# A gated cross-attention layer with experts on one core: the weighing of the probabilities one unit later, and a new order of TensorE's groups in a unit

## Chip, core and metric

One core of a Trainium2 chip runs the whole layer in one launch. Its engines are TensorE (PE, with its weight loads shown as PEld), VectorE (DVE), ScalarE (ACT), GpSimd (POOL) and SyncE (SP), which issues most DMAs. The metric is the device time of one execution in microseconds; lower is better.

## What is computed

The input x is 16 sequences of 128 tokens with 256 features, the context 16 times 128 rows of 192. Cut to what matters:

```python
x1  = layernorm(x)
q   = layer_norm(x1, g_norm) @ Wq            # 16 heads of 64
k,v = split(context @ Wkv)                   # with one null key and value in front
p   = softmax(q k^T / 8, masked)
x   = x + tanh(g_xattn) * layer_norm((p @ v) @ Wout, g_out)
h   = layernorm(x)
e   = argmax(softmax(h @ Wr))                # one of 8 experts a token
x   = x + tanh(g_ffn) * p_max * (gelu(h @ W1[e] + b1[e]) @ W2[e] + b2[e])
```

All in fp32; the mask is all ones and the result is 16 x 128 x 256.

## The kernel before

The kernel is written engine by engine: each engine has one program in a fixed order, and semaphores carry every dependence between them. Nothing reorders it; an instruction whose semaphore is late holds up all that stands behind it on its engine.

**Attention** is 32 units. Unit n works on group g = n // 8 (four sequences) and head pair hp = n % 8 (two heads of 64 fill 128 partitions). Work is spread over several units as a pipeline. In unit n TensorE's program (the loop after `turn_rows`, near line 940) was, in this order:

- `score(n)`: two products that lay the mask into ps_s (L766, the *mask products*) and eight for the scores (L773). It needs qT and kT of unit n and that the exponentials of unit n-1 have read ps_s.
- `add_out(n-2)`: twelve *output products* (L795) of the attention output oT with Wout into ps_acc. They need both parts of oT of unit n-2.
- `turn_probs(n-1)`: eight transposes (L813) of the probabilities of unit n-1 into ps_b and ps_c. They need the residual copy of oT of unit n-2 to have read ps_c.
- `project_q(n+1)` (L728, into ps_a) and `project_k(n+1)` (L714, into ps_d).
- `weigh(n-1)`: *weighing*, the product of v with the transposed probabilities into ps_c (L826). It needs both copies of the transposes of unit n-1.
- `project_v`: one unit of v (L738, five products into ps_b), in most units, ahead of its use.
- `side(n)`: one small task through ps_a: transposes of the next group's context or x (units hp 0 to 3), null scores (hp 4), transposes of h2, the normalised rows of the group before (hp 5), the router's logits (hp 6), the router's counts (hp 7). The last group has them at other places, group 0 some fewer.

Unlike the rest, the products of q, K, v and Wout run on pairs of a high and a low part of each operand (`wk_split`, `x_split`, `oT` and so on): ScalarE writes the high part, VectorE or GpSimd the residual.

VectorE's program in unit n (the loop that begins `maxima(n)`, near line 1668): `maxima(n)` (two row maxima L1623, with small operations behind each, the last L1635), `after_maxima(n)`, `take_probs(n-1)` (the two copies of the transposes, L1661), `denominator(n, 0)`, `after_first_denominator(n)`, `take_k(n+1)` (L1277), `after_keys(n)`, `denominator(n, 1)`, `null_probs(n)`, `oT_low(n-1)` (the residual, L1666), its share of v, and the low part of the side task. The functions `after_...` hold the pieces of `router`, the work on the group of sequences before: the layer norm of the attention output, its addition to x, h2 and the expert tables. Which piece stands in which unit is written there by hand: part 1 (L1368) in the fourth unit of a middle group behind the first denominator, part 4 (L1386) in the sixth behind the maxima, part 6 in the eighth, part 7 in the first unit of the group after. The last group has parts 0, 1 and 2 in unit 26, parts 3 and 4 in unit 27, part 6 in unit 29, part 7 and the early expert table in unit 30.

ScalarE in unit n: `exponentials(n, 0)` (four, L1116), `take_q(n+1)` (L1111), `exponentials(n, 1)`, `oT_high(n-1)` (the high part of oT, L1128), the copy of v, the high part of the side task. GpSimd multiplies the probabilities by the reciprocals (L620, once per half), and in unit 2 behind that makes the low parts of the second half of wk (`low_parts`, L590); it also scatters the rows of each group to the experts' lists.

**Units of v.** A unit of v is one sequence and half of the heads. `v_units(n)` says which of them unit n projects; the list of banks `V_BANKS` and the list `V_BY_DVE` say where the first ones land and who copies them.

**Experts.** Behind the last unit come 20 tiles of 128 tokens, each with the weights of one expert read by DMA, 16 and 8 groups of products (L999, L1009). The tables of the tail depend on the router's work on the last group.

```python
V_BY_DVE = ((0, 0, 1), (0, 0, 3), (0, 1, 1))
def turn_probs(n):      # its wait that matters here
    if n > 0:
        pe.wait_ge(oT_low_ready, n)
```

## Time and profile before

| | |
|---|---|
| median of 3 runs | 511.39 us (509.7 to 513.33) |
| the profiled execution | 510.8 us, of which the profile's span is 509.0 |
| TensorE busy in the span | 466.8 us (92%), its weight loads 400.2 |
| VectorE, ScalarE, GpSimd busy | 311.1, 229.2, 143.7 us |
| mean granted clock of TensorE | 0.98 of full speed |
| attention's units | from 20.84 us (scores of unit 0) to about 350 us |

The span is what the profiler recorded between the first and the last instruction; the profiled execution's own time is 1.8 us longer. TensorE is the busiest engine by far, but a share is an average over stages: set-up to about 20 us, the units, and the experts from about 350 us. A busy TensorE includes products at either level of its clock. Rows of the timeline give the start and length in us, engine, line, operation, what is written and read, the count, and in brackets the idle time of the engine before it with what ended it.

### The profile page before, as it was taken

The numbers are of one execution on the slowest core, as the hardware profiler recorded it, in microseconds if no ns is written. First come the engines' busy times: TensorE is split into PE (matmuls) and PEld (weight loads), VectorE is DVE, ScalarE is ACT, GpSimd is POOL, SyncE is SP. The second block draws the span as 40 slices with busy tenths as digits, with TensorE's granted clock in tenths as the row PEclk, the third lists the DMA queues.
The fourth block names the chain that finished last, engine by engine and source line by source line (L and its number), as shares of the span: only waits on it lengthen the run. The fifth ranks groups of instructions, "written<-read, shape, count | busy, mean of one in ns | idle before, by whom it ended". The sixth has DMA issues, their size and how long they took to land.

```text
span 509.0 us, 10590 instructions
## 1 busy us (share of the span) xinstructions
PE 466.8 (92%) x3649; PEld 400.2 (79%) x3649; DVE 311.1 (61%) x900; ACT 229.2 (45%) x858; POOL 143.7 (28%) x156
## 2 busy tenths in 40 slices
PE   5897999999999999999999799668897999999995
PEld 5576778878878878878877687557796999999994
DVE  4699886556887676887676976856663222222221
ACT  3355655455565555565554455323341322333231
POOL 3434631132523126523125223140223010111111
PEclk9799999999999999999999999979999999999998
DMA  8921886686100001000001000079927999999970
GB/s 245 291 73 66 254 260 218 198 290 197 34 2 1 1 1 44 1 2 1 2 0 44 1 1 3 2 232 338 376 69 247 381 374 368 340 330 316 331 265 19
DMA packets 62468, 79.13 MB, mean 155 GB/s; under 512 B 6154, under 2 KB 54733, under 8 KB 62416
## 3 DMA queue, kind: packets, MB, share of 16 engines
q1 hardware_dynamic: 60592, 74.19, 44.5%
q0 software_dynamic: 1728, 4.23, 2.2%
q8 instruction: 29, 0.48, 0.4%
q14 instruction: 23, 0.19, 0.1%
q10 hardware_dynamic: 96, 0.04, 0.0%
HBM read 55.99 MB, written 22.99 MB: 155 GB/s over the span
## 4 chain that ended last, share of the span: by engine, by line
PE 73%; DVE 20%; issue 4%; ACT 2%; POOL 1%; DVEq 0%; POOLq 0%
PE ps_acc L795 8%; PE ps_c L1009 7%; PE ps_a L728 7%; PE ps_acc L999 6%; PE ps_s L999 6%; PE ps_b L1009 6%; PE ps_b L738 6%; PE ps_c L826 5%; PE ps_d L714 4%; PE ps_s L773 4%; DVE rowmax L1623 2%; PE ps_b L813 2%; PE ps_c L813 2%; PE ps_s L766 2%; DVE probsT L1661 2%
## 5 line engine op out<-in xcount | busy, mean ns | idle before, releaser
L620 POOL TENSOR_TENSOR probs<-probs,recip 128x512 f32<-128x512 f32 x64 | 69.0, 1079 | 196.3 <-DVE recip L1646 196.3
L1116 ACT ACTIVATE probs<-ps_s,nmax 128x128 f32<-128x128 f32 x256 | 90.3, 365 | 74.3 <-DVE nmax L1632 74.3
L795 PE MATMUL ps_acc<-wout_split,oT 128*128 128x256 f32 x384 | 56.7, 300 | 9.8 <-DVE oT L1666 9.8
L795 PEld LDWEIGHTS ps_acc<-wout_split,oT 128*128 128x128 f32 x384 | 49.9, 198 | 14.3 <-DVE oT L1666 11.5
L1623 DVE TENSOR_REDUCE rowmax<-ps_s 128x4 f32<-128x512 f32 x64 | 44.0, 688 | 23.6 <-PE ps_s L773 21.5
L650 POOL DMA_INDIRECT out_dram<-y_sb,xs_sb x20 | 19.9, 994 | 125.3 <-DVE y_sb L1703 125.3
L728 PE MATMUL ps_a<-x_split,wq_split 128*128 128x512 f32 x192 | 53.4, 414 | 1.1 <-DVE x_split L1271 1.1
L1116 ACT ACTIVATION_READ_ACCUMULATOR probs<-ps_s,nmax 128x1 f32 x256 | 52.3, 204 | 0.0
L1208 ACT ACTIVATE hT<-ps_acc,b_cur 128x128 f32<-128x128 f32 x80 | 22.8, 368 | 51.6 <-PE ps_acc L999 42.5
L714 PE MATMUL ps_d<-ctx_split,wk_split 128*128 128x512 f32 x160 | 42.0, 393 | 2.2 <-DVE wk_split L1302 2.2
L826 PEld LDWEIGHTS ps_c<-probsT,v_sb 128*64 128x64 f32 x512 | 28.1, 139 | 19.4 <-DVE probsT L1661 10.1
L826 PE MATMUL ps_c<-probsT,v_sb 128*64 128x128 f32 x512 | 35.9, 283 | 7.9 <-DVE probsT L1661 7.9
L1208 ACT ACTIVATE hT<-ps_s,b_cur 128x128 f32<-128x128 f32 x80 | 22.6, 371 | 41.3 <-PE ps_s L999 36.6
L738 PE MATMUL ps_b<-wv_split,ctx_split 128*128 128x512 f32 x140 | 40.0, 416 | 1.2 <-DVE wv_split L1302 1.1
L728 PEld LDWEIGHTS ps_a<-x_split,wq_split 128*128 128x128 f32 x192 | 34.5, 193 | 7.3 <-issue 1.7
L999 PEld LDWEIGHTS ps_s<-xsT,w_sb 128*128 128x128 f32 x320 | 37.1, 192 | 2.4 <-issue 2.0
L999 PE MATMUL ps_s<-xsT,w_sb 128*128 128x128 f32 x320 | 37.5, 276 | 1.3 <-issue 1.3
L999 PEld LDWEIGHTS ps_acc<-xsT,w_sb 128*128 128x128 f32 x320 | 37.2, 192 | 1.7 <-issue 1.3
L999 PE MATMUL ps_acc<-xsT,w_sb 128*128 128x128 f32 x320 | 37.5, 276 | 0.7 <-DVE xsT L1603 0.6
L714 PEld LDWEIGHTS ps_d<-ctx_split,wk_split 128*128 128x128 f32 x160 | 30.0, 188 | 8.9 <-DVE wk_split L1302 2.4
L1009 PE MATMUL ps_b<-w_sb,hT 128*128 128x256 f32 x160 | 36.2, 380 | 0.0
L1009 PE MATMUL ps_c<-w_sb,hT 128*128 128x256 f32 x160 | 36.2, 380 | 0.0
(225 smaller groups left out, 773.7 us busy)
## 6 DMA issues: line engine op xcount, KB each, us to landing
w_sb<-in_L_ffn_W_dram SPq DMA_DIRECT2D x40, 1024.0 KB, 8.5
rows_list<-filling SPq DMA_DIRECT2D x8, 2210.0 KB, 8.5
xs_sb<-rows_list SPq DMA_DIRECT2D x21, 130.0 KB, 4.8
b_sb<-in_L_ffn_b_dram SPq DMA_DIRECT2D x20, 128.0 KB, 9.3
x_sb<-in_x_dram SPq DMA_DIRECT2D x4, 512.0 KB, 6.8
ctx_sb<-in_ctx_dram SPq DMA_DIRECT2D x4, 384.0 KB, 4.0
wq_raw<-in_L_xattn_Wq_dram SPq DMA_DIRECT2D x2, 512.0 KB, 6.4
wout_raw<-in_L_xattn_Wout_dram SPq DMA_DIRECT2D x1, 1024.0 KB, 10.9
```

Of the source, the lines that this page charges most:

```text
L620: pool.tensor_tensor(part, part, over(recip[:, half, :], 2, P), ALU.mult).then_inc(probs_ready, 1)
L714: ins = pe.matmul(ps_d[:, :], wk_split[:, w, hp * P:(hp + 1) * P], ctx_split[:, g % 2, c, :], start=(i == 0), stop=(i == 4))
L728: ins = pe.matmul(ps_a[:, :], wq_split[:, w, k, hp * P:(hp + 1) * P], x_split[:, g % 2, t, k, :], start=(i == 0 and k == 0), stop=(i == 2 ...
L738: ins = pe.matmul(v_bank(unit), ctx_split[:, g % 2, c, b * P:(b + 1) * P], wv_split[:, w, half * GP:(half + 1) * GP], start=(i == 0), stop ...
L773: ins = pe.matmul(ps_s[:, h * GP + b * P:h * GP + (b + 1) * P], qT[p, cols], kT[p, cols], start=False, stop=True, skip_group_check=True)
L795: ins = pe.matmul(ps_acc[:, b * D:(b + 1) * D], oT[:, o, b * P:(b + 1) * P], wout_split[:, w, hp, :], start=(hp == 0 and b % 2 == 0 and i ...
L826: ins = pe.matmul(ps_c[h * DH:(h + 1) * DH, b * P:(b + 1) * P], v_sb[:, half, b, at + h * DH:at + (h + 1) * DH], probsT[:, h * GT + b, :], ...
L999: ins = pe.matmul(ps_h[par][:, f * P:(f + 1) * P], w1_sb[j][:, c, f * P:(f + 1) * P], xsT[par][:, c, :], start=(c == 0), stop=(c == KD - 1))
L1009: ins = pe.matmul(ps_y[par], hT[par][:, f, :], w2_sb[j][:, f, :], start=(f == 0), stop=(f == FC - 1))
L1116: ins = act.activation(probs[n % 2][:, half * GT + b, :], ps_s[:, half * GP + b * P:half * GP + (b + 1) * P], ACT.Exp, bias=nmax[:, half, ...
L1208: act.activation(hT[par][:, f, :], ps_h[par][:, f * P:(f + 1) * P], ACT.Gelu, bias=b1_cur[par][:, f:f + 1]).then_inc(h_sb[par], 1)
L1623: dve.tensor_reduce(rowmax[:, half, :], ps_s[:, half * 512:(half + 1) * 512].rearrange("p (j n) -> p j n", n=P), AX_X, ALU.max).then_inc(r ...
```

## The change

In TensorE's loop, unit n now does: `score(n)`, `weigh(n-2)`, `project_k(n+1)`, `project_q(n+1)`, `turn_probs(n-1)`, `add_out(n-2)`, the tall side task, its unit of v, the rest of the side task. Weighing works on unit n-2 instead of n-1. A unit of v lands in ps_b behind the transposes, so it waits for the first copy of them (`pT_ready`). `turn_probs` itself, and its wait for the residual of the unit before, is unchanged.

On ScalarE `oT_high(n-2)` stands first in unit n. On VectorE `oT_low(n-2)` stands behind `after_maxima(n)`, and `take_probs(n-1)` behind the first denominator and K's copy. `low_wout` moves from the first denominator of unit 1 to behind K's copy. Unit 0 projects two units of v instead of four, unit 1 three instead of two, unit 2 one; from there on each unit of v comes one unit later, and the last, which stood in unit 27, in unit 28. The end of the loop gains a round: weighing of unit 30 stands behind it.

```diff
         def v_units(n):
             g, hp = divmod(n, HP)
-            if n < 4:
-                return ([(0, 0, b) for b in range(GT)], [(0, 1, 0), (0, 1, 1)], [(0, 1, 2)], [(0, 1, 3)])[n]
-            if hp < 4:
-                return [(g, 1, hp)]
-            return [(g + 1, 0, hp - 4)] if g + 1 < NG else []
+            if n < 2:
+                return ([(0, 0, 0), (0, 0, 1)], [(0, 0, 2), (0, 0, 3), (0, 1, 0)])[n]
+            if n <= GT:
+                return [(0, 1, n - 1)]
+            if hp == 0:
+                return [(g, 0, GT - 1)]
+            if hp <= GT:
+                return [(g, 1, hp - 1)]
+            return [(g + 1, 0, hp - GT - 1)] if g + 1 < NG else []
 
         V_UNITS = [u for n in range(UNITS) for u in v_units(n)]
-        V_BY_DVE = ((0, 0, 1), (0, 0, 3), (0, 1, 1))
-        V_BANKS = {(0, 0, 1): ps_c, (0, 0, 2): first_banks[2], (0, 0, 3): first_banks[3], (0, 1, 1): first_banks[2]}
+        V_BY_DVE = ((0, 0, 1), (0, 0, 3))
+        V_BANKS = {(0, 0, 1): ps_c, (0, 0, 3): first_banks[2], (0, 1, 0): first_banks[3]}
...
                 if n >= 2:
+                    weigh(n - 2)
+                if n + 1 < UNITS:
+                    project_k(n + 1)
+                    pe.wait_ge(q_ready, n + 1)
+                    project_q(n + 1)
+                if n >= 1:
+                    turn_probs(n - 1)
+                if n >= 2:
                     add_out(n - 2)
                 if n >= 2 and (n - 1) % HP == 0:
                     add_null(n // HP - 1)
-                if n >= 1:
-                    turn_probs(n - 1)
-                if n + 1 < UNITS:
-                    pe.wait_ge(q_ready, n + 1)
-                    project_q(n + 1)
-                    project_k(n + 1)
-                if n >= 1:
-                    weigh(n - 1)
                 tall_side(n)
+                if n >= 1 and v_units(n):
+                    pe.wait_ge(pT_ready, 2 * n - 1)
...
+            weigh(UNITS - 2)
+            turn_probs(UNITS - 1)
             add_out(UNITS - 2)
-            turn_probs(UNITS - 1)
             weigh(UNITS - 1)
...
             for n in range(UNITS):
+                if n >= 2:
+                    oT_high(n - 2)
                 exponentials(n, 0)
...
-                if n >= 1:
-                    oT_high(n - 1)
...
                 maxima(n)
                 after_maxima(n)
-                if n >= 1:
-                    take_probs(n - 1)
+                if n >= 2:
+                    oT_low(n - 2)
                 denominator(n, 0)
                 after_first_denominator(n)
                 if n + 1 < UNITS:
                     take_k(n + 1)
+                if n >= 1:
+                    take_probs(n - 1)
                 after_keys(n)
                 denominator(n, 1)
                 null_probs(n)
-                if n >= 1:
-                    oT_low(n - 1)
```

How the rows of TensorE's program stand in a unit (unit 5, the first without a side task; the lines of the kernel after are 4 higher). Before:

```order
L766 MATMUL ps_s<-mask_bias,head_one 128x512 x2
L773 MATMUL ps_s<-kT,qT 128x128 x8
L795 MATMUL ps_acc<-wout_split,oT 128x256 x12
L813 MATMUL ps_b<-ident,probs 128x128 x4
L813 MATMUL ps_c<-ident,probs 128x128 x4
L728 MATMUL ps_a<-x_split,wq_split 128x512 x6
L714 MATMUL ps_d<-ctx_split,wk_split 128x512 x5
L826 MATMUL ps_c<-probsT,v_sb 64x128 x8
```

And in the changed kernel, the same unit up to the output products:

```order
L770 MATMUL ps_s<-mask_bias,head_one 128x512 x2
L777 MATMUL ps_s<-kT,qT 128x128 x8
L830 MATMUL ps_c<-probsT,v_sb 64x128 x8
L718 MATMUL ps_d<-ctx_split,wk_split 128x512 x5
L732 MATMUL ps_a<-x_split,wq_split 128x512 x6
L817 MATMUL ps_b<-ident,probs 128x128 x4
L817 MATMUL ps_c<-ident,probs 128x128 x4
L799 MATMUL ps_acc<-wout_split,oT 128x256 x12
```

Weighing has moved from behind K to behind the scores, K ahead of q, and the output products from behind the scores to behind the transposes.

VectorE's program in unit 11, the fourth of group 1, from the end of the maxima to the residual. null_diff is the last operation of the maxima, att_cur router part 1, stage router part 2. Before:

```order
L1635 TENSOR_TENSOR null_diff<-nmax,nsn 128x8
L1661 COPY probsT<-ps_b 128x512
L1661 COPY probsT<-ps_c 128x512
L1641 TENSOR_TENSOR denom<-sums,null_exp 128x4
L1646 RECIPROCAL recip<-denom 128x4
L1368 SCALAR_TENSOR_TENSOR att_cur<-att_cur,mv_a,gout_row 128x256 x4
L1277 COPY kT<-ps_d 128x512
L1377 SCALAR_TENSOR_TENSOR stage<-att_cur,rstd_a,x_sb 128x256 x4
L1641 TENSOR_TENSOR denom<-sums,null_exp 128x4
L1646 RECIPROCAL recip<-denom 128x4
L1656 TENSOR_TENSOR null_p<-null_exp,recip 128x2x4
L1666 TENSOR_TENSOR oT<-ps_c,oT 128x512
```

In the changed kernel:

```order
L1644 TENSOR_TENSOR null_diff<-nmax,nsn 128x8
L1675 TENSOR_TENSOR oT<-ps_c,oT 128x512
L1650 TENSOR_TENSOR denom<-sums,null_exp 128x4
L1655 RECIPROCAL recip<-denom 128x4
L1376 SCALAR_TENSOR_TENSOR att_cur<-att_cur,mv_a,gout_row 128x256 x4
L1285 COPY kT<-ps_d 128x512
L1670 COPY probsT<-ps_b 128x512
L1670 COPY probsT<-ps_c 128x512
L1385 SCALAR_TENSOR_TENSOR stage<-att_cur,rstd_a,x_sb 128x256 x4
L1650 TENSOR_TENSOR denom<-sums,null_exp 128x4
L1655 RECIPROCAL recip<-denom 128x4
L1665 TENSOR_TENSOR null_p<-null_exp,recip 128x2x4
```

The residual moved from the end of the unit to directly behind the maxima (of a unit later), and the copies of the transposes to behind router part 1 and K's copy.

## Rows read from the trace of the kernel before

**Rows 1.** Busy time by stretch: stretch, length, PE, PEld, DVE, ACT, POOL, PEclk, DMA

```profile
60.00:280.00 220.00, 214.84 (x1828) 176.84 (x1827) 160.00 (x459) 120.51 (x481) 72.07 (x69) 1.00 0.25 81
```

**Rows 2.** Timeline of TensorE, unit 5 and the start of unit 6

```profile
76.67 0.39 PE L766 MATMUL ps_s<-mask_bias,head_one 64*128 64x512 bf16 x2
...
77.88 1.70 PE L795 MATMUL ps_acc<-wout_split,oT 128*128 128x256 f32 x12
79.42 0.60 PE L813 MATMUL ps_b<-ident,probs 128*128 128x128 f32 x4
...
80.21 1.63 PE L728 MATMUL ps_a<-x_split,wq_split 128*128 128x512 f32 x6
81.68 1.31 PE L714 MATMUL ps_d<-ctx_split,wk_split 128*128 128x512 f32 x5
82.93 1.09 PE L826 MATMUL ps_c<-probsT,v_sb 128*64 128x128 f32 x16
83.95 1.43 PE L738 MATMUL ps_b<-wv_split,ctx_split 128*128 128x512 f32 x5
85.31 0.39 PE L766 MATMUL ps_s<-mask_bias,head_one 64*128 64x512 bf16 x2
```

**Rows 3.** Timeline of unit 16: TensorE's first row, VectorE, TensorE's weighing

```profile
181.88 0.39 PE L766 MATMUL ps_s<-mask_bias,head_one 64*128 64x512 bf16 x2
...
185.01 0.18 DVE L1405 TENSOR_REDUCE r_sum<-r_b 128x4 f32<-128x32 f32 x1
...
187.86 0.69 DVE L1661 COPY probsT<-ps_b 128x512 f32<-128x512 f32 x1
...
189.20 1.09 PE L826 MATMUL ps_c<-probsT,v_sb 128*64 128x128 f32 x16 [1.01 <-DVE probsT L1661]
```

**Rows 4.** Timeline of ScalarE in unit 12: the high part of oT

```profile
151.76 0.60 ACT L1128 ACTIVATE oT<-ps_c 128x512 fp32r<-128x512 f32 x1 [0.18 <-PE ps_c L826]
```

**Rows 5.** Timeline of VectorE in unit 13: router part 4 and the copy behind it

```profile
157.26 1.38 DVE L1386 TENSOR_SCALAR h<-stage,mv_h,rstd_h 128x256 f32<-128x256 f32 x4
...
159.17 0.69 DVE L1661 COPY probsT<-ps_b 128x512 f32<-128x512 f32 x1
```

**Rows 6.** Timeline: TensorE's output products in unit 12, VectorE's router part 1 in unit 26

```profile
145.61 1.69 PE L795 MATMUL ps_acc<-wout_split,oT 128*128 128x256 f32 x12 [0.82 <-DVE oT L1666]
...
285.17 2.43 DVE L1368 SCALAR_TENSOR_TENSOR att_cur<-att_cur,mv_a,gout_row 128x256 f32<-128x256 f32 x4
```

**Rows 7.** The page's costliest groups: busy us, mean ns of one | idle before

```profile
L1116 ACT ACTIVATE probs<-ps_s,nmax 128x128 f32<-128x128 f32 x256 | 90.3, 365 | 74.3 <-DVE nmax L1632 74.3
```

**Rows 8.** Timeline of units 26 and 27, VectorE and TensorE

```profile
281.65 1.40 DVE L1248 BATCH_NORM_STATS2 stats<-att_cur 128x6 f32<-128x256 f32 x4
...
283.69 0.69 DVE L1661 COPY probsT<-ps_b 128x512 f32<-128x512 f32 x1
...
288.43 0.39 PE L766 MATMUL ps_s<-mask_bias,head_one 64*128 64x512 bf16 x2 [0.95 <-issue]
...
291.17 2.93 PE L795 MATMUL ps_acc<-wout_split,oT 128*128 128x256 f32 x12 [1.46 <-DVE oT L1666]
```

**Rows 9.** Timeline of the first units: VectorE, GpSimd, TensorE

```profile
31.21 0.69 DVE L1277 COPY kT<-ps_d 128x512 f32<-128x512 f32 x1
...
58.00 2.56 POOL L590 TENSOR_TENSOR wk_split<-wk_raw,wk_split 128x512 fp32r<-128x512 f32 x2
...
61.58 1.30 PE L714 MATMUL ps_d<-ctx_split,wk_split 128*128 128x512 f32 x5
```

**Rows 10.** Timeline of TensorE at the ends of units 28 and 29

```profile
309.33 0.30 PE L756 MATMUL ps_a<-ident,tall 128*128 128x128 f32 x1 [0.49 <-ACT tall L1169]
...
318.96 1.69 PE L795 MATMUL ps_acc<-wout_split,oT 128*128 128x256 f32 x12 [0.67 <-DVE oT L1666]
```

**Rows 11.** Timeline of TensorE behind the last unit: the first expert rows

```profile
346.78 0.44 PE L920 MATMUL ps_b<-ident,xn_s 128*128 128x128 f32 x2 [1.49 <-DVE xn_s L1590]
```

**Rows 12.** Busy time by stretch, columns as in rows 1

```profile
290.00:295.00 5.00, 3.83 (x21) 3.83 (x21) 4.65 (x19) 1.71 (x9) 1.04 (x1) 0.66 0.00 0
```

More of the change, by code:

```diff
@@ L963, in _ @@
                     pe.wait_ge(cols_ready, 1)
-                if n == 1:
-                    pe.wait_ge(wv_low, 4)
                 for i, unit in enumerate(v_units(n)):
+                    if n == 1 and i == 2:
+                        pe.wait_ge(wv_low, 4)
                     if n == 1 and i == 1:
@@ L1196, in _ @@
                     take_null(n // HP - 1)
+            oT_high(UNITS - 2)
             oT_high(UNITS - 1)
@@ L1532, in after_keys @@
                 g, hp = divmod(n, HP)
+                if n == 1:
+                    low_wout()
                 if 1 <= n < NG:
@@ L1690, in _ @@
                     early_rows()
+            oT_low(UNITS - 2)
             take_probs(UNITS - 1)
```

1 line of the change is left out of this document (removed).

## Prediction

> **What bounds the kernel now.** I read the table of stretches first: between 60 and 280 us TensorE is busy 214.8 of 220 us [rows 1], so TensorE's own work sets the pace and only 5.2 us of waits are there to be won. Then its timeline, one unit at a time. I write t for the time since a unit's mask products began. A unit in which it waits for nothing lasts 8.64 us (76.67 to 85.31), and the starts in it give what each group takes in the stream [rows 2]: scores 1.21, output products 1.54, transposes 0.79, q 1.47, K 1.25, weighing 1.02, v 1.36. The change adds and removes no product in this stage, so these lengths stay; what changes is where TensorE waits. So I walk the new order through a unit and compare each wait with the old one.
>
> **The slack, old and new.** Old order: weighing stands at t = 6.26 and needs both copies of the transposed probabilities, which VectorE makes after the maxima and after whatever piece of the router stands behind them (I call its length the hold, D). Unit 16 shows it: scores from 181.88, the router's piece from 185.01 (t = 3.13) to 187.86, so D = 2.85; weighing starts at 189.20 after a wait of 1.01 [rows 3]. So a hold costs D - 1.84.
>
> New order: scores 0, weighing 1.21, K 2.23, q 3.48, transposes 4.95, output products 5.74, v 7.28. The transposes of unit n-1 keep their wait for the residual of unit n-2 (L1666), since both use ps_c, and that residual now stands behind maxima and hold. Weighing takes 1.09 [rows 3] and ends at 2.3; ScalarE's copy takes 0.60 and starts about 0.1 behind it [rows 4], so it ends at 3.0, before VectorE is free at 3.13. The residual takes as long as the copies of its size, 0.69 [rows 3], and ends at 3.8 + D; with 0.1 for the signal TensorE goes on at 3.9 + D, against 4.95. A hold costs D - 1.05: 0.8 more than before. That is the heart of the forecast. The wait of weighing for the copies disappears (it has nearly a unit), but a wait with less slack takes its place. In a unit without a hold neither waits: v at 7.28 needs the first copy, done by about 6.4.
>
> ScalarE's copy also moves ahead of the exponentials, whose maxima are ready at about t = 2.3; it delays them 0.7. I cost that at nothing: the copy of q behind the first four waits for q at 4.95 in any case, and the last four end near 7.1, before the next scores need them at 8.6. In a unit without v (7.3 long) that cover is 0.2.
>
> **The terms.**
> Units 16 and 24 (the router's last piece): 2.85 - 1.05 = 1.80 against 1.01 [rows 3], +0.79 each, +1.6.
> Units 13 and 21 (normalised rows of h2): the hold runs from 157.26 to 159.17, 1.91 [rows 5]; 0.86 against 0.07, +1.6 for the two. The holds of units 15 and 23 are one short piece of six small operations, near 1.1; they stay inside the new slack or cost 0.1: +0.1.
> Units 11 and 19: here a piece of 2.43 (the same operation in unit 26 [rows 6]) stands behind the first denominators. Before, only K's copy was behind it, and it surfaced as a wait of 0.82 in the next unit [rows 6]. Now the copies of the probabilities are behind it too, and v waits for the first. The exponentials from 3.0, four at 0.365 [rows 7] and the null one, end near 4.8; denominators to 5.2; the piece to 7.6; K's copy to 8.3; the first copy to 8.95. v starts at 9.05 instead of 7.28: 1.8, +1.0 each, +2.0.
> Units 26 and 27 hold three pieces and one. Before: 0.2 at weighing (hold 281.65 to 283.69, 2.04), 0.95 ahead of the scores, 1.46 ahead of the output products [rows 8], and these twelve products took 2.93 where the same took 1.70 [rows 2], 1.2 more: 3.9. Now: 1.0 at the transposes of 26; the 2.43 piece from about 6.2, K's copy to 9.4, the first copy to 10.1, v at 10.2 where 8.3 was due, 1.9; 1.0 again in unit 27 and 0.2 for h2: 4.1. +0.2.
> v: the two products taken out of unit 0 leave only idle time, since the scores of unit 1 wait there for K, whose copy runs at 31.21 behind a long piece of VectorE [rows 9]. They come back as v in unit 28, which had none: +1.3, less the 0.49 for which unit 28 waited on ScalarE [rows 10], +0.8.
> Units 29 and 30: before, 0.67 [rows 10] and once more 1.0 for the router's last piece; now 1.8: +0.1.
> Units 3 and 4: K of unit 4 needs the second half of its split weights, whose low parts GpSimd makes from 58.00 for 2.56 [rows 9], behind the probabilities of unit 2. K stood late enough (61.58 [rows 9]); the new order wants it at 57.7. Low parts come 0.3 to 0.5 later, since the copies of unit 1 now precede statistics and q's low parts on VectorE: K at 61.0. Before, K (1.25), weighing (1.02), v (1.27) and a turn (0.5) stood from 61.58 to the next unit, 4.05. Now K, q, transposes, output products, v and turn, 6.85, stand from 61.0: unit 4 begins 2.2 later. Unit 4's own hold (about 1.7) costs 0.65 against 1.16 before, but VectorE enters it late with statistics and masks; I take nothing for it. +2.2.
> Units 0 to 2 end where they did: VectorE's chain of null weights, K's copy, wv's low parts and wout's low parts is the same length, and I add 0.1.
> The end: unit 31 is a chain on VectorE (tables, maxima, residual, copies), in which TensorE is idle for about 6 us in one piece. It ends in a transpose of expert rows that today waits 1.49 for VectorE's normalised rows [rows 11], which come by a DMA behind GpSimd's scatter; that is released at the same t of unit 30 as before. I take 0. Behind it the last output products and the experts follow as they do now, so what the attention stage loses, the kernel loses.
>
> Sum: 1.6 + 1.6 + 0.1 + 2.0 + 0.2 + 0.8 + 0.1 + 2.2 + 0.1 = 8.7. The profiled execution took 510.8 us (span 509.0), 0.6 under the median of the three runs (511.39): 510.8 + 8.7 = 519.5 us.
>
> **Bounds.** The new slack of 1.05 could be 0.6 (where a split of turned rows delays the maxima by 0.3) or 1.5; it acts eight times, so plus or minus 3. The order of the groups could cost or give 0.05 at each of 31 units, 1.5. The start lies between 0.5 (low parts on time) and 3.5 (unit 4 late as well). The end lies between -2 (one round of TensorE and VectorE less behind the tables) and +3 (the last rounds at half clock).
>
> **The clock.** Between 290 and 295 us the granted clock was 0.66 of full speed [rows 12], a mix of the two levels, 1.2 and 2.4 GHz, behind waits of 0.95 and 1.46 close together; the 1.01 in unit 16 had no such cost (weighing 1.09 long [rows 3]). My sum counts no loss at the new waits. The Trainium skill, "TensorE: Matmul & The Clock Gate", section "HAM oscillation", says that each long enough gap sends the array back to half rate and the matmuls behind it run cold. By it the waits of unit 3 and of unit 31 are the candidates; the result would be that of the second rival.
>
> **Rivals.**
> 1. The slack is larger than I reckon and VectorE absorbs the holds, so that the waits in units 11 to 27 stay as they were. For it: VectorE is waiting at the end of most units. Against: in unit 16 nothing but the hold stands between maxima and the copy. Then only start and v remain, +3: 514. Chance 0.18.
> 2. The clock falls at the new waits too: about 1.0 (a little under the 1.2 of unit 27) for each of unit 3, units 11, 19 and 26 and the end, +5: 524.5. For it: the row at 291.17 [rows 8]. Against: through all the waits between 60 and 280 us the granted clock was 1.00 [rows 1]. Chance 0.14.
> 3. Faster: the weighing lag removes the waits on both copies and residual and opens no new ones, because the residual is ready well before the transposes in every unit. This decides in unit 16: if the transposes there wait under 0.3. Then 5.2 of [rows 1] and about 4 of units 26 to 30 go, start and v cost 3: about 505. Chance 0.07.
>
> **Chances.** The forecast, 519.5, has 0.61 with its own range 515.5 to 523. A difference of 1% (5.1 us) is about what a measurement here can tell from none. Slower by over 1% is above 516.5: nine tenths of the forecast's 0.61 and rival 2, 0.68. Within 1%: rival 1 and the low edge of the forecast, 0.25. Faster: 0.07. The range runs from 513 to 526 and leaves out rival 3 and the far ends.
>
> **What would show it.** Right: transposes (L813 in the old numbering) waiting for the residual in units 13, 16, 21, 24 for 0.9 to 1.8 us; v waiting for the copies in 11, 19, 26 for about 1.8; K of unit 4 waiting near 57.7 us for GpSimd for about 3; weighing waiting for nothing; unit 28 near 9.4 long; the distance from the scores of unit 30 to the experts as before. Wrong: transposes that wait for nothing in unit 16, or an experts' stage that is itself shorter or longer by over 1 us.

## The result, and the profile after

The changed kernel took 521.18 us (median of 4 runs, 517.65 to 523.85); the kernel before took 512.18 us (median of 4, 509.7 to 513.33). The ratio is 1.018, its 95% interval 1.010 to 1.026: slower, and by about what was forecast (519.5). The profiled execution took 523.85 us with a span of 522.0; the span before was 509.0, so the two traces differ by 13.0 us. That is more than the 9.0 between the medians: this profile is of the slowest of the four executions. Their mean granted clock went with their time: 0.973 and 0.974 in the two shorter ones, 0.963 and 0.964 in the two longer ones. The traces also differ in where the time went, and there the forecast did much less well than in its sum. I cut the span at the mask products of each unit and at the experts' first product. The column "again" is a second profile of the changed kernel (e0 below), "change" is after less before:

| stretch | before | after | again | change | forecast |
|---|---|---|---|---|---|
| set-up, to unit 0 | 20.84 | 21.65 | 20.75 | +0.81 | 0 |
| units 0 to 4 | 55.83 | 63.81 | 63.30 | +7.98 | +2.3 |
| units 5 to 30 | 249.54 | 252.00 | 252.06 | +2.46 | +6.4 |
| unit 31 to the experts | 23.43 | 23.53 | 23.28 | +0.10 | 0 |
| the experts | 159.4 | 161.0 | 160.2 | +1.6 | 0 |

The last line isn't the change's. Nothing in that stage was changed, and it was 159.3 to 161.1 us long in the twelve traces of this case. The three traces with 161.0 or more (this one, e2 and e7) each have five us between 400 and 410 in which the granted clock was 0.66 or 0.67; the other nine, at 159.3 to 160.2, have none there.

**A unit without a wait.** TensorE's timeline in unit 5, beside [rows 2]:

```profile
85.46 0.39 PE L770 MATMUL ps_s<-mask_bias,head_one 64*128 64x512 bf16 x2
...
86.67 1.09 PE L830 MATMUL ps_c<-probsT,v_sb 128*64 128x128 f32 x16
87.70 1.42 PE L718 MATMUL ps_d<-ctx_split,wk_split 128*128 128x512 f32 x5
88.96 1.55 PE L732 MATMUL ps_a<-x_split,wq_split 128*128 128x512 f32 x6
90.34 0.60 PE L817 MATMUL ps_b<-ident,probs 128*128 128x128 f32 x4
...
91.14 1.68 PE L799 MATMUL ps_acc<-wout_split,oT 128*128 128x256 f32 x12
92.65 1.33 PE L742 MATMUL ps_b<-wv_split,ctx_split 128*128 128x512 f32 x5
93.91 0.39 PE L770 MATMUL ps_s<-mask_bias,head_one 64*128 64x512 bf16 x2
```

From start to start the unit is 8.45 us, not 8.64: q takes 1.38 behind K where it took 1.47 behind the transposes, v 1.26 instead of 1.36, the output products 1.51 instead of 1.54. I had taken these lengths as fixed.

**The holds.** TensorE and VectorE in unit 16, beside [rows 3]:

```profile
191.11 0.39 PE L770 MATMUL ps_s<-mask_bias,head_one 64*128 64x512 bf16 x2
...
194.24 0.18 DVE L1413 TENSOR_REDUCE r_sum<-r_b 128x4 f32<-128x32 f32 x1
...
197.08 0.69 DVE L1675 TENSOR_TENSOR oT<-ps_c,oT 128x512 fp32r<-128x512 f32 x1
197.88 0.63 PE L817 MATMUL ps_b<-ident,probs 128*128 128x128 f32 x4 [1.75 <-issue]
```

The router's piece begins at t = 3.13 and lasts 2.84, the residual stands behind it, and the transposes wait 1.75 us for it (the brackets say "issue" because another semaphore of theirs had come earlier). The forecast was D - 1.05 = 1.80. Unit 13 and unit 11:

```profile
168.63 0.63 PE L817 MATMUL ps_b<-ident,probs 128*128 128x128 f32 x4 [0.78 <-issue]
```

```profile
147.46 2.42 DVE L1376 SCALAR_TENSOR_TENSOR att_cur<-att_cur,mv_a,gout_row 128x256 f32<-128x256 f32 x4
149.91 0.69 DVE L1285 COPY kT<-ps_d 128x512 f32<-128x512 f32 x1
150.52 0.68 DVE L1670 COPY probsT<-ps_b 128x512 f32<-128x512 f32 x1
151.25 1.42 PE L742 MATMUL ps_b<-wv_split,ctx_split 128*128 128x512 f32 x5 [1.67 <-DVE probsT L1670]
```

0.78 against a forecast of 0.86, and v's new wait 1.67 against 1.8: part 1 now stands ahead of K's copy and of the copy that v waits for.

**The first units.** TensorE in unit 1 and unit 3, and what it waited for on GpSimd:

```profile
33.22 0.49 PE L770 MATMUL ps_s<-mask_bias,head_one 64*128 64x512 bf16 x2 [2.70 <-issue]
...
35.34 1.87 PE L784 MATMUL ps_d<-as_cols,qT 128*128 128x2 f32 x8
37.63 2.47 PE L718 MATMUL ps_d<-ctx_split,wk_split 128*128 128x512 f32 x5 [0.42 <-DVE nsn L1638]
39.90 2.76 PE L732 MATMUL ps_a<-x_split,wq_split 128*128 128x512 f32 x6
...
62.37 2.48 POOL L594 TENSOR_TENSOR wk_split<-wk_raw,wk_split 128x512 fp32r<-128x512 f32 x2
...
64.90 2.50 PE L718 MATMUL ps_d<-ctx_split,wk_split 128*128 128x512 f32 x5 [3.41 <-POOL wk_split L594]
67.20 2.76 PE L732 MATMUL ps_a<-x_split,wq_split 128*128 128x512 f32 x6
```

K of unit 4 waits 3.41 us for the low parts, as forecast, but K itself then takes 2.50 us and q 2.76, where they take 1.42 and 1.55 in unit 5. The table of stretches says why (columns as in rows 1; the second last group is the granted clock):

```profile
33.00:37.00 4.00, 3.78 (x26) 3.55 (x26) 2.42 (x7) 0.00 (x0) 1.04 (x1) 0.55 0.00 0
65.00:70.00 5.00, 5.00 (x13) 3.83 (x14) 1.71 (x5) 0.90 (x5) 1.87 (x2) 0.50 1.09 337
345.00:350.00 5.00, 4.58 (x22) 4.36 (x24) 2.51 (x8) 2.10 (x13) 3.01 (x3) 0.50 0.96 328
```

0.50 is the lower of the two levels, 1.2 GHz. Behind the idle time of 2.70 and of 3.41 us, and of 5.66 us in unit 31, TensorE works at half rate; in unit 31 it did so before the change too (granted clock 0.55 from 335 to 340 us). Note also what a reader could misread: busy PE rises with it, since a cold product is counted as long as it lasts. The page after has

```profile
PE 473.6 (91%) x3649; PEld 408.2 (78%) x3649; DVE 306.9 (59%) x899; ACT 224.5 (43%) x859; POOL 143.7 (28%) x156
```

with 6.8 us more of busy TensorE than before for the same 3649 instructions.

### The profile page after: what moved, and what is told of

It is laid out like the page before. It is cut to its first block, busy times and chain, and to the rows that moved or that the text cites. A ratio compares the mean times of both kernels' runs of the same rounds, so it can differ in the third digit from the quotient of the medians.

```text
span 522.0 us, 10593 instructions
## 1 busy us (share of the span) xinstructions
PE 473.6 (91%) x3649; PEld 408.2 (78%) x3649; DVE 306.9 (59%) x899; ACT 224.5 (43%) x859; POOL 143.7 (28%) x156
## 4 chain that ended last, share of the span: by engine, by line
PE 80%; DVE 11%; issue 4%; ACT 2%; POOL 1%; DVEq 0%; POOLq 0%
PE ps_a L732 8%; PE ps_acc L799 8%; PE ps_d L718 7%; PE ps_c L1016 7%; PE ps_acc L1006 7%; PE ps_b L742 7%; PE ps_s L1006 6%; PE ps_b L1016 6%; PE ps_c L830 5%; PE ps_s L777 5%; PE ps_b L817 3%; PE ps_c L817 2%; PE ps_s L770 2%; DVE att_cur L1376 2%; PE ps_b L696 2%
## 5 line engine op out<-in xcount | busy, mean ns | idle before, releaser
L799 PE MATMUL ps_acc<-wout_split,oT 128*128 128x256 f32 x384 | 54.8, 293 | 0.0
L1123 ACT ACTIVATION_READ_ACCUMULATOR probs<-ps_s,nmax 128x1 f32 x256 | 53.7, 210 | 0.0
L718 PE MATMUL ps_d<-ctx_split,wk_split 128*128 128x512 f32 x160 | 47.6, 429 | 6.5 <-POOL wk_split L594 3.4
L1135 ACT ACTIVATE oT<-ps_c 128x512 fp32r<-128x512 f32 x32 | 19.1, 598 | 65.4 <-PE ps_c L830 65.4
L732 PEld LDWEIGHTS ps_a<-x_split,wq_split 128*128 128x128 f32 x192 | 38.4, 201 | 10.7 <-issue 1.7
L718 PEld LDWEIGHTS ps_d<-ctx_split,wk_split 128*128 128x128 f32 x160 | 28.8, 196 | 16.4 <-issue 5.9
L1142 ACT ACTIVATE v_sb<-ps_b 128x512 f32<-128x512 f32 x29 | 17.4, 598 | 54.2 <-PE ps_b L742 54.2
L1006 PEld LDWEIGHTS ps_acc<-xsT,w_sb 128*128 128x128 f32 x320 | 38.8, 199 | 1.7 <-issue 1.3
L1006 PE MATMUL ps_acc<-xsT,w_sb 128*128 128x128 f32 x320 | 39.1, 283 | 0.7 <-DVE xsT L1612 0.6
L1006 PE MATMUL ps_s<-xsT,w_sb 128*128 128x128 f32 x320 | 37.5, 276 | 1.3 <-issue 1.3
L817 PE MATMUL ps_b<-ident,probs 128*128 128x128 f32 x128 | 21.0, 290 | 16.9 <-DVE oT L1675 8.8
```

What stands on the lines that cost most here:

```text
L718: ins = pe.matmul(ps_d[:, :], wk_split[:, w, hp * P:(hp + 1) * P], ctx_split[:, g % 2, c, :], start=(i == 0), stop=(i == 4))
L732: ins = pe.matmul(ps_a[:, :], wq_split[:, w, k, hp * P:(hp + 1) * P], x_split[:, g % 2, t, k, :], start=(i == 0 and k == 0), stop=(i == 2 ...
L799: ins = pe.matmul(ps_acc[:, b * D:(b + 1) * D], oT[:, o, b * P:(b + 1) * P], wout_split[:, w, hp, :], start=(hp == 0 and b % 2 == 0 and i ...
L817: ins = pe.transpose(bank[:, j * P:(j + 1) * P], probs[n % 2][:, half * GT + j, :], ident[:, :])
L1006: ins = pe.matmul(ps_h[par][:, f * P:(f + 1) * P], w1_sb[j][:, c, f * P:(f + 1) * P], xsT[par][:, c, :], start=(c == 0), stop=(c == KD - 1))
L1123: ins = act.activation(probs[n % 2][:, half * GT + b, :], ps_s[:, half * GP + b * P:half * GP + (b + 1) * P], ACT.Exp, bias=nmax[:, half, ...
```

## The experiments

Each kernel was timed beside the kernel before, which took 510.8 to 511.5 us. Ratios are to it. Two theories stood at the start. **A**: the loss is a sum of separate waits, each at its own place, which go when the work in front of them goes. **B**: the waits only move, since VectorE's chain or the order itself sets the pace. The columns e1 to e10 are the experiments below. The lengths of the units that the edits touched, in us:

| unit | before | after | e1 | e2 | e3 | e4 | e7 | e8 | e9 | e10 |
|---|---|---|---|---|---|---|---|---|---|---|
| 1 | 14.24 | 16.55 | 16.50 | 13.53 | 16.47 | 16.60 | 16.37 | 13.40 | 13.41 | 12.45 |
| 2 | 9.07 | 9.42 | 9.59 | 9.86 | 9.47 | 9.45 | 10.11 | 10.25 | 10.27 | 11.36 |
| 3 | 10.32 | 15.14 | 13.35 | 13.90 | 15.19 | 15.07 | 9.67 | 9.59 | 9.59 | 9.62 |
| 4 | 11.04 | 11.13 | 11.55 | 11.09 | 11.10 | 11.22 | 11.80 | 11.79 | 10.13 | 10.13 |
| 11 | 9.04 | 10.80 | | | 10.80 | 8.88 | 10.79 | 8.87 | 8.87 | 8.87 |
| 12 | 10.61 | 9.75 | | | 9.75 | 10.35 | 9.76 | 9.76 | 9.77 | 9.77 |
| 13 | 9.73 | 10.29 | | | 9.33 | 9.33 | 10.28 | 9.33 | 9.32 | 9.32 |
| 16 | 10.25 | 10.90 | | | 8.97 | 8.97 | 10.89 | 8.97 | 8.98 | 8.97 |
| 26 | 9.91 | 11.21 | | | | | | 11.21 | 11.66 | 11.21 |
| 27 | 12.52 | 10.52 | | | | | | 10.52 | 11.39 | 10.54 |

### e0: the changed kernel again

> The changed kernel once more, unaltered, for a second profile. If the cold clock in units 1 and 3 belongs to the order of the work, it is there again at the same products; if it depends on where in the chip's own rhythm an execution starts, the length of unit 1 differs (about 14.3 instead of 16.6) while every unit from 5 to 30 is the same to 0.05 us. Time 518 to 524 us, and 8 to 9 us over the kernel before by the median.

521.52 us (520.89 to 523.62), ratio 1.022 (1.019 to 1.026). Units 5 to 30 are the same to 0.02 us each, and the cold stretches are there again, in unit 3 as

```profile
63.68 2.50 PE L718 MATMUL ps_d<-ctx_split,wk_split 128*128 128x512 f32 x5 [3.44 <-POOL wk_split L594]
65.98 2.76 PE L732 MATMUL ps_a<-x_split,wq_split 128*128 128x512 f32 x6
```

They aren't an accident of one profile. All six profiles of kernels with two units of v in unit 0 (after, e0, e1, e3, e4, e7) have the cold stretch in unit 1, which is 16.37 to 16.60 us long, and all four with late low parts and K ahead of the transposes have it in unit 3 (14.85 to 15.19). The time was 10.2 us over the kernel before, a little more than the 8 to 9 expected.

### e1: K of unit 4 behind the transposes

```diff
-                    project_k(n + 1)
+                    if n != 3:
+                        project_k(n + 1)
...
+                if n == 3:
+                    project_k(n + 1)
```

> The changed kernel, with K of unit 4 (in unit 3 alone) put behind q and the transposes again; nothing else moved. Theory A (unit 3 loses by the wait for GpSimd's low parts, 3.4 us, and by the half clock behind it, about 2.2 us on K, q and transposes): the wait before that K falls under 1 us, K and q in unit 3 take 1.3 to 1.6 us again instead of 2.5 and 2.8, unit 3 lasts 10 to 11 us instead of 15.1, the kernel gains 4 to 5 us. Rival B (the clock in unit 3 falls because of the idle and cold start of units 0 and 1, the wait is a bystander): unit 3 gains only the wait, 2.5 to 3.4 us, and its products stay at half clock. Rival C (the start is hidden behind a later bound): gain under 1 us.

519.75 us (518.7 to 522.38), ratio 1.017 (1.013 to 1.022). Unit 3 took 13.35 us, less than 15.14 but far from the 10 to 11 of theory A. The wait had only moved:

```profile
61.34 1.63 PE L732 MATMUL ps_a<-x_split,wq_split 128*128 128x512 f32 x6 [0.81 <-DVEq L1581]
64.88 0.63 PE L817 MATMUL ps_b<-ident,probs 128*128 128x128 f32 x4 [1.91 <-issue]
...
65.69 2.19 PE L718 MATMUL ps_d<-ctx_split,wk_split 128*128 128x512 f32 x5
```

q waited 0.81 for its own low parts, and the transposes 1.91 for the residual, behind maxima that came late and slowly:

```profile
61.28 0.69 DVE L1635 TENSOR_REDUCE rowmax<-ps_s 128x4 f32<-128x512 f32 x1
62.01 0.73 DVE L1644 SCALAR_TENSOR_TENSOR nmax<-rowmax,nsn 128x4 f32<-128x4 f32 x1
...
63.37 0.59 DVE L1644 SCALAR_TENSOR_TENSOR nmax<-rowmax,nsn 128x4 f32<-128x4 f32 x1
...
61.41 2.53 POOL L594 TENSOR_TENSOR wk_split<-wk_raw,wk_split 128x512 fp32r<-128x512 f32 x2
```

An operation on 128x4 that takes 0.17 us elsewhere took 0.73 and 0.59 beside GpSimd's low parts. So the low parts themselves were in the way, not only the wait for them. Neither the 10 to 11 us of theory A nor the 2.5 to 3.4 us of rival B came true. That led to the next edit.

### e7: GpSimd's low parts a unit earlier

```diff
                 normalise(n, 0)
-                normalise(n, 1)
-                if n == 2:
+                if n == 1:
...
+                normalise(n, 1)
```

> The changed kernel, with GpSimd's low parts of wk made in unit 1, between the two halves of its probabilities, where GpSimd is idle for 6 us, instead of in unit 2 behind them. Theory A (the late low parts are the whole reason for unit 3's length: the wait of 3.4, the half clock behind it, and through the shared work with VectorE slow maxima): no wait ahead of K in unit 3, the transposes wait about 0.7 us for the residual, unit 3 lasts 10 to 10.5 us instead of 15.1, gain 3.5 to 5 us. Rival B (VectorE is late in unit 3 anyway, by statistics and q's low parts, as the run with K behind the transposes hinted with 13.35): unit 3 stays over 12.5 us, gain under 2.5 us.

517.58 us (516.44 to 519.07), ratio 1.013 (1.010 to 1.017). Unit 3 fell from 15.14 to 9.67 us, more than expected: no wait ahead of K, and K warm.

```profile
60.40 1.42 PE L718 MATMUL ps_d<-ctx_split,wk_split 128*128 128x512 f32 x5
63.82 0.63 PE L817 MATMUL ps_b<-ident,probs 128*128 128x128 f32 x4 [0.62 <-issue]
...
74.72 0.63 PE L817 MATMUL ps_b<-ident,probs 128*128 128x128 f32 x4 [1.85 <-issue]
```

The 5.5 us are the wait of 3.41 and some 2.8 of half rate, less the 0.62 that is late next. Unit 2 and unit 4 gave back 0.7 each, so that 4.1 is left; unit 4's own hold now shows, 1.85 long.

### e2: four units of v in unit 0

The banks of the first units of v and three waits go with it.

```diff
-                return ([(0, 0, 0), (0, 0, 1)], [(0, 0, 2), (0, 0, 3), (0, 1, 0)])[n]
+                return ([(0, 0, b) for b in range(GT)], [(0, 1, 0)])[n]
...
-        V_BANKS = {(0, 0, 1): ps_c, (0, 0, 3): first_banks[2], (0, 1, 0): first_banks[3]}
+        V_BANKS = {(0, 0, 1): ps_c, (0, 0, 2): first_banks[2], (0, 0, 3): first_banks[3]}
...
```

> The changed kernel, with four units of v in unit 0 as before the change and one in unit 1 instead of three; all later units of v as in the changed kernel. Theory A (two products of v taken out of unit 0 left TensorE idle for 2.7 us, the clock fell, and unit 1 ran cold at the cost of 2.3 us): the idle time ahead of the scores of unit 1 falls to about 0.5 us, K of unit 2 takes 1.3 to 1.4 us instead of 2.5, and unit 1 lasts 13 to 14.3 us instead of 16.6; the kernel gains 2.5 to 3.5 us. Rival B (unit 1 is bound by VectorE's low parts and copies, whatever TensorE's clock): unit 1 stays within 0.5 us of 16.6, no gain.

518.36 us (515.87 to 519.14), ratio 1.011 (1.007 to 1.015). Unit 1 took 13.53 instead of 16.5 us, and unit 0 (11.2) grew no longer than that of the changed kernel (11.57): TensorE idled there for 2.70 us and now for 0.44. The null scores were warm again, K was not:

```profile
32.16 0.39 PE L770 MATMUL ps_s<-mask_bias,head_one 64*128 64x512 bf16 x2 [0.44 <-issue]
33.38 1.05 PE L784 MATMUL ps_d<-as_cols,qT 128*128 128x2 f32 x8
35.52 2.47 PE L718 MATMUL ps_d<-ctx_split,wk_split 128*128 128x512 f32 x5 [1.09 <-DVE nsn L1637]
37.79 2.02 PE L732 MATMUL ps_a<-x_split,wq_split 128*128 128x512 f32 x6
```

The gain of 3.0 is what is left of several things: two units of v (1.3 each) left unit 1 for time in which TensorE idled, the scores and null scores took 1.7 less at full rate, and against that TensorE now waited 1.09 and 1.00 us for VectorE and 0.86 for ScalarE in the unit, where it had waited 0.42 and 0.23. The half rate of K and q that is left costs nothing here. In e10, below, the same stretch ran at full rate:

```profile
35.38 1.40 PE L718 MATMUL ps_d<-ctx_split,wk_split 128*128 128x512 f32 x5 [1.09 <-DVE nsn L1636]
...
41.55 1.08 PE L751 MATMUL ps_d<-x_split,wqn_twice 128*32 128x128 f32 x32 [2.51 <-DVE probsT L1668]
```

What K and q were shorter by, TensorE waited for VectorE behind them, 2.51 instead of 1.00. Units 0 to 2 together took 34.59, 34.60, 34.69 and 34.69 us in the four traces with four units of v (e2, e8, e9, e10), 34.47 before the change and 37.54 after it. So with four units of v in unit 0 it is VectorE, for which TensorE waits, that sets the end of this stretch, and with two it is TensorE, which waits 0.65 us in all of unit 1.

### e3: the holds behind the residual

The router's parts 4, 6 and 7 move from `after_maxima` to the place behind K's copy and the copies of the transposes, for the middle groups (units 13, 15, 16, 21, 23, 24).

```diff
-                if hp == 0 and g > 1:
-                    router(g - 2, 7)
-                if 0 < g < NG - 1:
-                    if hp == 5:
-                        router(g - 1, 4)
-                    if hp == 7:
-                        router(g - 1, 6)
...
+                if hp == 0 and g > 1:
+                    router(g - 2, 7)
+                if 0 < g < NG - 1:
+                    if hp == 5:
+                        router(g - 1, 4)
+                    if hp == 7:
+                        router(g - 1, 6)
```

> The changed kernel, with the router's pieces of the middle groups that stand behind the maxima (part 4 in units 13 and 21, part 6 in 15 and 23, part 7 in 16 and 24) moved behind the copies of the transposes in the same unit. Theory A (each such piece holds the residual, and the transposes wait for its length less 1.05 us): the waits of the transposes of 0.78 in units 13 and 21 and of 1.75 in 16 and 24 go to zero, no new wait over 0.3 us, and the kernel gains 5.1 us, 4.5 to 5.5. Rival B (the pieces come due elsewhere: maxima or reciprocals late in the next unit): the four waits go, waits of the same size stand in units 14, 17, 22 and 25, gain under 1.5 us.

513.45 us (510.39 to 515.76), ratio 1.002 (0.999 to 1.005). Units 13 and 21 lost 0.96 us each, 16 and 24 1.93, 15 and 23 0.16; together 6.1, and no new wait appeared. Unit 16 has

```profile
194.87 0.60 PE L817 MATMUL ps_b<-ident,probs 128*128 128x128 f32 x4
```

with no brackets. Theory A holds here, and this alone brings the kernel back to the time before. The median fell by about 8 us, more than these 6.1, but the ten times spread over 5.4 us; the lengths of the units are the measure of the edit, not the median.

### e4: router part 1 behind the copies as well

```diff
-                if 0 < g < NG - 1 and hp == 3:
-                    router(g - 1, 1)
...
+                        router(g - 1, 1)
```

> The run with the holds behind the copies, and also router part 1 of units 11 and 19 moved there, ahead of part 2. Theory A (the wait of v for the first copy, 1.67 and 1.31 us, is paid by part 1; but VectorE's work in the unit is the same, so with the unit shorter by that the maxima of units 12 and 20 come later against TensorE, and the transposes there wait for the residual by about 1.2 us): units 11 and 19 last 8.9 to 9.1 instead of 10.8 and 10.5, units 12 and 20 last 10.7 to 11.0 instead of 9.75, gain 1.0 to 1.6 us in the two pairs together. Rival B (VectorE catches up in the longer unit 12): the pairs gain 1.9 and 1.5, 3.4 together.

On top of the edit before: 511.43 us (510.63 to 512.82), ratio 1.001 (0.999 to 1.002). Units 11 and 19 lost 1.92 and 1.60 us, units 12 and 20 gained 0.60 and 0.33. The sum, 2.6, lies between the theories, because part 1 also became shorter at its new place, 1.66 instead of 2.42:

```profile
149.09 1.66 DVE L1376 SCALAR_TENSOR_TENSOR att_cur<-att_cur,mv_a,gout_row 128x256 f32<-128x256 f32 x4
150.78 1.67 DVE L1385 SCALAR_TENSOR_TENSOR stage<-att_cur,rstd_a,x_sb 128x256 f32<-128x256 f32 x4
```

In the changed kernel GpSimd normalised probabilities (1.13 us from 147.68) while part 1 ran; here it had ended at 148.57, before part 1 began.

### e6: the kernel before, with its output products behind the transposes

```diff
+                if n >= 1:
+                    turn_probs(n - 1)
                 if n >= 2:
                     add_out(n - 2)
...
-                if n >= 1:
-                    turn_probs(n - 1)
```

> The kernel before the change, with the output products put behind the transposes, next to q and K; nothing else moved. In the changed kernel a unit without waits lasts 8.45 us against 8.64 before. Theory A (a change between plain fp32 products and products of the high and low parts costs about 0.1 us; the changed order has four such changes in a unit, the old six, and this one four): units without waits last 8.45, and the kernel gains 0.15 to 0.19 us in some 25 units, 3.5 to 5 us. Rival B (the shorter unit comes of where K or weighing stand, or of the wait of v): units stay at 8.64, and the kernel is within 1 us. Rival C (the transposes, 1.5 us earlier, wait for probabilities and residual): new waits of 0.5 us and more ahead of the transposes, slower.

512.66 us (507.83 to 515.37), ratio 1.002 (0.998 to 1.005). This was to explain the 0.19 us by which a unit without waits had become shorter. It gave 0.07 (8.57 against 8.64): q takes 1.39 here, directly behind the output products, and 1.47 behind the transposes. v kept its 1.36. My theory of 0.1 for each change between fp32 and split products fails; who q's predecessor is explains a part, and v's part stays open. The same kernel showed half rate in unit 1, where the kernel before showed none, though its program up to there is the same. The first row is the kernel before, the others this one:

```profile
43.31 1.08 PE L747 MATMUL ps_d<-x_split,wqn_twice 128*32 128x128 f32 x32 [1.91 <-DVE kT L1277]
```

```profile
44.77 1.94 PE L747 MATMUL ps_d<-x_split,wqn_twice 128*32 128x128 f32 x32 [1.94 <-DVE kT L1277]
46.63 2.50 PE L738 MATMUL ps_acc<-wv_split,ctx_split 128*128 128x512 f32 x5
```

So behind a wait of about 1.9 us in a thinly filled stretch the clock fell in one execution and not in another, of programs that are the same up to there. It cost as much as the change did there: unit 1 took 16.70 us against 14.24 in the kernel before, and units 0 to 2 37.63 against 34.47. The opposite happened in unit 27. The waits of 0.95 and 1.46 us behind which the kernel before ran at half rate [rows 8] are here too (0.94 and 1.50), and the granted clock stayed at 1.00:

```profile
294.85 0.63 PE L813 MATMUL ps_b<-ident,probs 128*128 128x128 f32 x4 [1.50 <-issue]
```

Unit 27 took 11.46 us instead of 12.52.

### e8: the four edits together

> The changed kernel with four things together: four units of v in unit 0, GpSimd's low parts in unit 1, the middle groups' router pieces behind the copies, and part 1 there too, with part 2 moved on to unit 12 and 20 ahead of part 3. Sum of the parts if they add: v 2.5, low parts 4, holds 6.1, parts 1 and 2 2.5 to 3.4: 15 to 16 us under the changed kernel, so 505 to 507 us, 1.0 to 1.3% under the kernel before. Rival (the gains of the start overlap, since a cold clock in unit 1 or 3 is there in some executions of every variant): 508 to 510.

Four units of v in unit 0, the low parts early, the holds behind, and part 1 behind the copies with part 2 a unit later. 503.32 us (503.14 to 504.37), ratio 0.986 (0.984 to 0.989): 1.4% faster than the kernel before. The span is 501.4, 20.6 less than after the change; unit 31 begins 18.6 earlier. Each unit has the length that it had with its own edit alone, to 0.15 us (table), but for unit 2, on which two edits act, and units 12 and 20: these took 10.35 and 10.09 in e4 and take 9.76 and 9.77 here, now that part 2 stands in them and no longer in the units before. So the gains add, which is what theory A says, but for 1.2 us in unit 3 that e2 had won too and that the early low parts give only once.

### e9: the residual ahead of every hold

The largest wait left among the first units was that of unit 4, 1.84 us for the residual. In this kernel the residual stands ahead of `after_maxima` in every unit.

```diff
                 maxima(n)
-                after_maxima(n)
                 if n >= 2:
                     oT_low(n - 2)
+                after_maxima(n)
```

> The kernel of e8_four_fixes with one edit: in every unit VectorE makes the residual of the outputs (oT, two copies) ahead of that unit's maxima instead of behind them. Theory A: the output products end early, so the residual is ready when VectorE is free and no longer stands behind maxima and hold; the transposes of unit 4 then wait 0.2 to 0.5 us instead of 1.85, the waits of the transposes in units 26 and 27 go (1.9 us), and the maxima come later by 0.7 us, which nobody waits for: about 501 us, ratio 0.980 to 0.984. Theory B: the maxima that come 0.7 us later delay the exponentials, the denominators and with them the copies of the probabilities; v and the null scores of the next unit then wait, regular units grow from 8.45 to 8.6 or more, and the time is that of e8_four_fixes or longer: 503 to 507 us.

(The first sentence of this expectation is inexact: the edit puts the residual behind the maxima and ahead of the hold.) 504.56 us (503.03 to 506.6), ratio 0.988 (0.985 to 0.990), no better than the four edits. The time is that of theory B, but not for its reason: a unit without waits did not grow (unit 5 8.44, unit 6 11.89). Unit 4 gained the 1.66 us, but units 26 and 27 lost 1.3: in unit 26 v waited 2.50 us where it had waited 1.40, and behind that wait TensorE ran at half rate (v 1.87 long instead of 1.43, the scores of unit 27 1.92 instead of 1.05, granted clock 0.66 from 280 to 285 us), which it did not do there in the kernel of the four edits.

```profile
279.55 1.87 PE L742 MATMUL ps_b<-wv_split,ctx_split 128*128 128x512 f32 x5 [2.50 <-DVE probsT L1668]
...
281.75 1.92 PE L777 MATMUL ps_s<-kT,qT 64*128 64x128 f32 x16
```

And unit 30, shorter by 1.44, gave nothing. Unit 31 began 1.75 us earlier, but its transposes only 0.23: the first row is the kernel of the four edits, the second this one.

```profile
326.88 1.11 PE L817 MATMUL ps_b<-ident,probs 128*128 128x128 f32 x4 [5.67 <-DVE oT L1673]
```

```profile
326.65 1.11 PE L817 MATMUL ps_b<-ident,probs 128*128 128x128 f32 x4 [7.20 <-DVE oT L1673]
```

Both wait for the same run of VectorE, which makes the early tables ahead of the maxima of unit 31 and began them at 318.38 and 318.16. There VectorE sets the end, and a wait that TensorE loses in unit 30 comes back in unit 31.

### e10: the same in units 2 to 4 only

```diff
                 maxima(n)
+                if 2 <= n <= 4:
+                    oT_low(n - 2)
                 after_maxima(n)
-                if n >= 2:
+                if n > 4:
                     oT_low(n - 2)
```

> The kernel of e8_four_fixes with the residual of the outputs ahead of the piece that stands behind the maxima (the hold) in units 2 to 4 only; from unit 5 on it stays behind the hold. Theory A: in e9_residual_first the early residual cost units 26 and 27 1.3 us (v there waited 2.50 instead of 1.40 us for the copy of the probabilities, because the residual now stood ahead of the hold and the piece behind it), and it gave 1.7 us in unit 4. Here units 26 and 27 are 11.21 and 10.52 us long again and unit 4 stays at 10.1: unit 31 begins 1.6 us earlier than in e8_four_fixes and the experts too, since VectorE's tables in unit 30 and 31 then start earlier by the same: span 499.8, ratio 0.981 to 0.985. Theory B: the end of the attention stage is set elsewhere (VectorE's tables, the expert rows' DMA) and swallows it, as it did with 1.5 of the 1.75 us by which unit 31 began earlier in e9_residual_first: span 501.2 to 501.5.

504.06 us (502.83 to 504.35), ratio 0.986 (0.982 to 0.989). Units 26 and 27 were 11.21 and 10.54 us again and unit 4 stayed at 10.13, as theory A said:

```profile
70.66 0.63 PE L817 MATMUL ps_b<-ident,probs 128*128 128x128 f32 x4 [0.18 <-issue]
```

The set-up was 0.65 us longer in this profile, so unit 31 began only 0.88 earlier and the first expert rows 0.70 earlier than in the kernel of the four edits. The span is 501.1, where theory A asked for 499.8 and theory B for 501.2 to 501.5; without the longer set-up it would be about 500.5, between the two. What unit 4 won does arrive at the first expert rows in this trace (0.70 and the 0.65 of the set-up), but in the whole time it can't be told from nothing.

## Why the prediction came out as it did

The sum was right within 1.7 us of the median, but two of its parts were far off and cancelled, and that is luck: units 0 to 4 cost 5.7 us more than forecast, units 5 to 30 3.9 less. Two other parts of the difference between the traces, 0.8 in the set-up and 1.6 in the experts, are not the change's.

**Holds: right.** The law D - 1.05 gave 1.80, 0.86, 1.0 and 1.0 for the waits in units 16, 13, 26 and 27; measured were 1.75, 0.78, 0.91 and 1.02. Units 13, 16, 21 and 24 together cost 2.4 us and not 3.2, since the groups of products in them became shorter too (see the unit without a wait, below). Taking the holds away took the waits away and opened no new ones. Rival 1, a larger slack, is excluded, and rival 3 too: the transposes of unit 16 waited, where it wanted under 0.3.

**Units 11 and 19: right in mechanism.** v waited 1.67 and 1.31 against 1.8; the two pairs with units 12 and 20 cost 1.4 instead of 2.0.

**A unit without a wait: wrong.** "The change adds and removes no product in this stage, so these lengths stay" failed. Units 5 to 10, 17, 18 and 25, which I had left unchanged, were 0.10 to 0.19 us shorter each, 1.4 together. The terms of the sum had none for the length of the groups; it stood only in the bounds, as 0.05 a unit.

**Units 26 and 27: the size was wrong.** Forecast +0.2, measured -0.7. Waits of 0.91 and 1.02 at the transposes and 1.41 at v were there, where 1.0, 1.0 and 1.9 had been reckoned, and no product of the two units ran at half rate:

```profile
295.00:300.00 5.00, 2.91 (x22) 2.69 (x23) 4.93 (x10) 1.80 (x9) 2.38 (x2) 1.00 0.00 0
```

The granted clock was 1.00 in every stretch of five us from 285 to 310 us, which holds both units, where it had been 0.66 in unit 27 before [rows 12]. I had counted 1.2 us for that stretch in the old sum as if the old order always had it. It does not follow that the new order removes it: in e6 the old waits stood in unit 27 without it, and in e9 it came back behind a longer wait. Units 5 to 30 in all: +2.5 instead of +6.4.

**Units 3 and 4: the size was wrong.** The wait of K, 3.41 us, was forecast (about 3); the clock that fell behind it was not in the sum. Forecast +2.2, measured +4.9, and the difference is about the 2.8 us by which K, q and the first transposes were longer. The cost of the whole, wait and clock, is shown by the early low parts (unit 3 at 9.67).

**Units 0 to 2: wrong.** "I add 0.1" failed by 3 us. I had looked at VectorE's chain and not at what unit 1 takes on: a unit of v more, 1.3, and all of its scores, null scores, K and q at half rate, behind the 2.70 us of idle time that the two units of v had filled. "Leave only idle time" was true of unit 0 and said nothing of unit 1. VectorE's chain does set the end at 34.6 us when unit 0 has four units of v (e2, e8 to e10); with two, TensorE's own work in unit 1 reaches past it, to 37.5. How the 3 us divide between v and the clock no run shows, and one profile of the kernel before is a thin base for them: that kernel with e6's small edit took 37.63 for these units, when its own clock fell in unit 1. Probably few of its executions were like that: all but 3 of the 52 beside the experiments had a mean granted clock of 0.976 or more, the profiled one 0.980, and e6's profile 0.973.

**Unit 28, units 29 and 30, the end: right in size.** Unit 28 was 9.31 long (9.4), units 29 and 30 +0.04 (0.1), the end +0.1 (0). But one reason was not the right one: the normalised rows (xn_s) for which the first transpose of expert rows waits start directly behind VectorE's last residual (at 357.67, the residual at 357.06) and were not held by a DMA.

**The clock, rival 2: half true.** It asked for a cold stretch at each of unit 3, units 11, 19 and 26 and the end. No wait in the changed kernel between 75 and 310 us, the longest 1.75, cost any clock; unit 3 did, and unit 1, which it had not named, and in unit 31 it added nothing, as the kernel before had it there as well and the stretch from there to the experts has the same length in both traces (23.43 and 23.53). By the rule of the Trainium skill, "TensorE: Matmul & The Clock Gate", section "HAM oscillation", the waits of unit 3 and 31 were the candidates, and there the trace agrees (granted clock 0.50 in both). The clock fell behind the 2.70 us of unit 1 as well, which I had not read out of the rule. Had I counted unit 3, the sum would have been 2.8 higher, 522.3, nearer to the profile after (523.85) and further from its mechanism in the middle.

## What to carry to other kernels

Where work is moved one unit later, write down for every consumer what now stands between its operand and it, on the producing engine; here each hold behind the maxima was to cost 0.8 us more, because the transposes now waited for a copy that had moved behind it, and it cost 0.6. Price the first units by themselves, with the clock: filling idle time with work that is needed later was worth 3.0 us here, and starting GpSimd's low parts one unit earlier took 5.5 off unit 3, of which units 2 and 4 gave 1.4 back. And before taking a wait away near the end of a stage, see which engine's run ends it: 1.5 of 1.75 us came back there.

## What the runs showed of the hardware that I had not expected

- The same product has another length behind another neighbour: q 1.38 to 1.39 us behind K or the output products, 1.47 behind the transposes. For v (1.26 against 1.36) no experiment shows which neighbour does it.
- VectorE's operations with two operands in SBUF took longer beside a GpSimd operation: nmax 0.73 instead of 0.17 us, router part 1 2.42 instead of 1.66; the row maxima, which read PSUM, kept their 0.69. In e1 the second nmax ended at 63.96, as GpSimd's low parts did (63.94). The Trainium skill, "SBUF — State Buffer", section "SBUF: two separate sides", says that the two engines share a port pair that one of them holds for a whole instruction, also when VectorE reads two operands from SBUF against a GpSimd operation that reads SBUF; the rows agree.
- The length of a wait alone does not tell whether TensorE runs at half rate behind it. It did behind 2.70, 3.41 and 5.66 us in the changed kernel (2.70 and 3.44 in units 1 and 3 of its second profile), behind 1.94 in e6, and behind 2.50 between full units in e9. It did not behind 1.91 at the place of e6's 1.94 in the kernel before, nor behind 2.51 in unit 1 of e10 (granted clock 1.00 from 38 to 50 us), nor behind 1.75 between full units. Behind 0.95 and 1.46 close together it did in the kernel before and, behind 0.94 and 1.50 at the same place, did not in e6. In e2, behind 3.34, K was still warm (1.43) and only q cold (2.57). What decides between these is not settled by the runs.
